# An attention slot in a new instruction order on all engines, with token rows and router logits from one run of matmuls

## The edit

Each of `slot`'s loops becomes a written list. The output token rows and the logits of one half of the tokens come from the same stationary yT: its moving operand is the identity beside the router's weights, 136 columns, and the two halves of the tokens go to the two shared banks. Before, y's rows came from four transposes and the logits from eight passes of eight columns. The w, u, q, k and v projections can be issued in two halves. Two scratch tiles of the expert plan share memory with a third.

```diff
-BANK = {..., "w": 0, "lg": 1, "y": 0, ...}
+BANK = {..., "w": 1, "lg": 1, "y": 0, ...}
...
-        wr_sb = sb_attention("wr_sb", [P, C, NE])
+        ident_wr = sb_attention("ident_wr", [P, C, P + NE])
...
+        for c in range(C):                                  # SyncE, once
+            sp.dma_start(ident_wr[:, c, (1 - c) * P:(1 - c) * P + NE], wr[c * P:(c + 1) * P, :]).then_inc(wr_in, 16)
+        for c in range(C):                                  # VectorE, once
+            dve.tensor_copy(ident_wr[:, c, c * NE:c * NE + P], ident[:, :]).then_inc(ident_copied, 1)
...
             def d_y(t, p):
-                b = begin("y", t)
+                banks_of = begin("lg", t), begin("y", t)
                 pe.wait_ge(drained[BANK["w"]], uses("w", t).value)
-                transposes(gen3[b], yT).then_inc(filled[b], 1)
-
-            def d_lg(t, p):
-                b = begin("lg", t)
-                pe.wait_ge(drained[BANK["w"]], uses("w", t).value)
-                for c in range(C):
+                for c, b in enumerate(banks_of):
                     for k in range(C):
-                        ins = pe.matmul(gen[b][:, c * NE:(c + 1) * NE], yT[:, k, c * P:(c + 1) * P], wr_sb[:, k, :],
-                                        start=(k == 0), stop=(k == C - 1))
-                ins.then_inc(filled[b], 1)
+                        ins = pe.matmul(gen[b][:, k * P:k * P + P + NE], yT[:, k, c * P:(c + 1) * P], ident_wr[:, k, :],
+                                        start=(k == 0), stop=(k == C - 1), skip_group_check=True)
+                    ins.then_inc(filled[b], 1)
...
             def choose(t, p):
-                dve.tensor_scalar(lg[:, :, :], gen[b][:, 0:C * NE]..., CLAMP, -CLAMP, ALU.min, ALU.max).then_inc(drained[b], 1)
+                for c, use in enumerate(("lg", "y")):
+                    b = BANK[use]
+                    dve.wait_ge(filled[b], uses(use, t).value)
+                    ins = dve.tensor_scalar(lg[:, c, :], gen[b][:, P:P + NE], CLAMP, -CLAMP, ALU.min, ALU.max)
+                ins.then_inc(lg_ready, 1)
...
             def ev_y(t, p):
                 act.wait_ge(y_out, (t * 16).value)
-                act.activation(y_tok[:, :, :], gen3[b], ACT.Copy).then_inc(drained[b], 1)
+                act.wait_ge(lg_ready, (t + 1).value)
+                for c, use in enumerate(("lg", "y")):
+                    b = BANK[use]
+                    act.activation(y_tok[:, c, :]..., gen[b][:, 0:C * (P + NE)]...[:, :, 0:P], ACT.Copy).then_inc(drained[b], 1)
```

More of the change, by code:

```diff
@@ L53 @@
 VW = 32
[L56 to L57 removed]
+BANK = {"xT": 0, "o2a": 1, "o2b": 0, "q": 1, "k": 0, "oT": 1, "w": 1, "lg": 1, "y": 0, "u": 1, "v": 0,
+        "maxT": 1, "rt": 1, "vT": 0}
 SLOT_USES = (("xT", 2), ("o2a", -1), ("o2b", -1), ("q", 2), ("k", 2), ("oT", -1), ("w", -1), ("lg", -1),
@@ L172, in adaln_moe @@
         past_jumps = sb("past_jumps", [P, BIGS, NE])
+        jobs_to = past_jumps[:, 0:NE, :]
+        over_bigs = past_jumps[:, 0:UNITS // 4, :].rearrange("p u e -> p (u e)").rearrange("p (e u) -> p e u", e=NE)
         over_units = past[:, 0:UNITS, :].rearrange("p u e -> p (u e)").rearrange("p (e u) -> p e u", e=NE)
@@ L299, in adaln_moe @@
         ident_ready = sem("ident_ready")
+        ident_copied = sem("ident_copied")
+        lg_ready = sem("lg_ready")
         rows_ready = sem("rows_ready")
@@ L500, in load_x, with store_part @@
                 sp.dma_start(s1_all[p][:, :], cond[bass.ds(t.value, 1), 0:D].to_broadcast([P, D])).then_inc(x_in[p], 16)
[L502 to L508, removed]
+            def store_part(t, p, n):
+                parts, first, third = ((qparts, q1_ready, q3_ready), (kparts, k1_ready, k3_ready))[n]
+                sp.wait_ge(first, (t + 1).value)
+                sp.wait_ge(third, (t + 1).value)
+                sp.dma_start(parts_rows[n, p].rearrange("c n m s -> m c n s"), parts[:, :, :, :])\
+                    .then_inc(parts_out[n], 16)
             def load_stack(t, p, half):
@@ L565, in pro @@
                 load_x(Count(2), 0)
-                store_parts(Count(1), 1)
+                store_part(Count(1), 1, 0)
+                store_part(Count(1), 1, 1)
                 load_stack(Count(1), 1, 0)
@@ L576, in slot @@
                 if has(s, 2):
-                    store_parts(s + 2, p)
+                    store_part(s + 2, p, 0)
+                if has(s, 3):
+                    copy_x(s + 3, 1 - p)
+                if has(s, 2):
+                    store_part(s + 2, p, 1)
+                if has(s, 2):
+                    load_stack(s + 2, p, 0)
                 if has(s, -1):
                     store_y(s - 1, 1 - p)
-                if has(s, 2):
-                    load_stack(s + 2, p, 0)
                 if has(s, 1):
@@ L690, in slot @@
                 if has(s, 2):
-                    split(s + 2, p)
+                    small_parts(s + 2, "q", qparts, qrest, q2_ready, q3_ready)
+                if has(s, 2):
+                    small_parts(s + 2, "k", kparts, krest, k2_ready, k3_ready)
                 if has(s, 3):
@@ L878, in ev_y @@
             def ev_y(t, p):
-                b = BANK["y"]
                 act.wait_ge(y_out, (t * 16).value)
-                act.wait_ge(filled[b], uses("y", t).value)
-                act.activation(y_tok[:, :, :], gen3[b], ACT.Copy).then_inc(drained[b], 1)
+                act.wait_ge(lg_ready, (t + 1).value)
+                for c, use in enumerate(("lg", "y")):
+                    b = BANK[use]
+                    act.activation(y_tok[:, c, :].rearrange("p (k n) -> p k n", k=C),
+                                   gen[b][:, 0:C * (P + NE)].rearrange("p (k n) -> p k n", k=C)[:, :, 0:P], ACT.Copy)\
+                        .then_inc(drained[b], 1)
             def ex_gap(t, p):
@@ L955, in slot @@
             def slot(s, p):
[L956 to L982, removed]
@@ new lines, in slot @@
+                if has(s, -1):
+                    ev_o(s - 1, 1 - p, 1)
+                if has(s, 2):
+                    ev_xT(s + 2, p)
+                if has(s, 0):
+                    exps(s, p, 0)
+                if has(s, 2):
+                    parts_free(s + 2, 0)
+                    first_part(s + 2, p, "q", WQ, qparts, q1_ready)
+                if has(s, 0):
+                    exps(s, p, 1)
+                if has(s, 0):
+                    exps(s, p, 2)
+                if has(s, 2):
+                    parts_free(s + 2, 1)
+                    first_part(s + 2, p, "k", WK, kparts, k1_ready)
@@ new lines, in slot @@
+                if has(s, -1):
+                    ev_oT(s - 1, 1 - p)
+                if has(s, 0):
+                    exps(s, p, 3)
+                if has(s, 0):
+                    exps(s, p, 4)
+                if has(s, 0):
+                    exps(s, p, 5)
+                if has(s, 0):
+                    exps(s, p, 6)
+                if has(s, -1):
+                    ev_y(s - 1, 1 - p)
+                if has(s, 0):
+                    exps(s, p, 7)
+                if has(s, 0):
+                    exps(s, p, 8)
@@ new lines, in slot @@
+                if has(s, -1):
+                    ex_gap(s - 1, 1 - p)
+                if has(s, 0):
+                    exps(s, p, 9)
+                if has(s, 0):
+                    exps(s, p, 10)
+                if has(s, 0):
+                    ev_u(s, p)
+                if has(s, 0):
+                    exps(s, p, 11)
+                if has(s, 1):
+                    ev_v(s + 1, 1 - p)
+                if has(s, 0):
+                    exps(s, p, 12)
+                if has(s, 0):
+                    exps(s, p, 13)
@@ L983, in slot @@
+                if has(s, 0):
+                    exps(s, p, 14)
+                if has(s, 0):
+                    exps(s, p, 15)
+                if has(s, 0):
+                    ev_o(s, p, 0)
+                if has(s, 2):
+                    ev_vT(s + 2, p)
                 for n in range(PIECES):
@@ L1184, in choose @@
             def choose(t, p):
[L1186 to L1189, removed]
+                for c, use in enumerate(("lg", "y")):
[3 more added lines that the diff above has]
+                ins.then_inc(lg_ready, 1)
             def choose_top(t, p):
-                b = BANK["lg"]
-                met = ahead(dve, uses("lg", t))
+                met = ahead(dve, t + 1)
                 dve.wait_ge(const_ready, CONSTANTS)
-                dve.wait_ge(drained[b], met)
+                dve.wait_ge(lg_ready, met)
                 for c in range(C):
@@ L1321, in slot @@
             def slot(s, p):
[L1322 to L1373, removed]
@@ new lines, in slot @@
+                if has(s, 1):
+                    maxima(s + 1, 1 - p, 0)
+                if has(s, 1):
+                    maxima(s + 1, 1 - p, 1)
+                if has(s, 2):
+                    ev_xT_low(s + 2, p)
+                if has(s, 1):
+                    maxima(s + 1, 1 - p, 2)
```

(264 more changed lines are left out.)

26 lines of the change are left out of this document (12 added, 14 removed).

## The program it belongs to

```python
x = x * s1[:, None, :]; x = (x - mu) * rsqrt(var + 1e-5)
q, k = heads((x @ Wq.T) * q_dc), heads((x @ Wk.T) * k_dc)
v_flat = (x @ Wv.T) * v_dc * s2
out = (softmax(q k^T * 16**-0.5) v) @ Ww.T * w_dc + (v_flat @ Wu.T) * u_dc   # y
logits = clip(y @ Wr, -CLAMP, CLAMP)            # 8 experts
top_v, top_i = top_k(logits, 2)                 # weights: softmax of the two
pos = running count of each expert; kept = pos < cap
ye = (silu(xe @ W1) * (xe @ W3)) @ W2           # per expert, kept tokens
return x + sum of weight * ye over the two experts
```

## The kernel as it stood

| quantity | value |
|---|---|
| time, median of three runs | 2115.86 us (2112.1 to 2118.91) |
| profiled execution, own time | 2117.75 us |
| profiled execution, span | 2116.0 us |
| granted TensorE clock, mean over the span | 0.976 |
| TensorE busy | 1990.9 us (94%) |
| TensorE weight loads busy | 1654.1 us (78%) |
| VectorE busy | 1427.3 us (67%) |
| ScalarE busy | 1112.8 us (53%) |
| GpSimd busy | 877.4 us (41%) |

### One profiled run, no edit

The page is one execution under the profiler, slowest core; times in us unless marked ns, Lnnn a source line. Parts: engine busy times, 40 slices in busy tenths (PEclk is TensorE's granted clock), DMA queues, the critical chain, the costliest instruction groups (busy, mean ns, idle before and its releaser), DMA issues.

```text
span 2116.0 us, 42885 instructions
## 1 busy us (share of the span) xinstructions
PE 1990.9 (94%) x14206; PEld 1654.1 (78%) x14206; DVE 1427.3 (67%) x3199; ACT 1112.8 (53%) x1979; POOL 877.4 (41%) x797
## 2 busy tenths in 40 slices
PE   5799999999999999669999999999999999999997
PEld 4577777767776776359898898988989889898896
DVE  6788888888888787546665666656666566565662
ACT  2455556655566555435555554545555455554552
POOL 3233333333333332235454553645536454364532
PEclk8899999999999999779999999999999999999998
DMA  3466655656665565033352232442415314134131
GB/s 114 119 131 126 134 131 129 125 129 134 128 132 129 133 133 154 13 137 100 91 195 81 33 121 57 101 143 37 137 36 162 84 33 144 23 101 142 28 86 20
DMA packets 144723, 221.48 MB, mean 105 GB/s; under 512 B 28455, under 2 KB 124332, under 8 KB 141392
## 3 DMA queue, kind: packets, MB, share of 16 engines
q1 hardware_dynamic: 106752, 110.23, 23.1%
q0 software_dynamic: 37840, 109.54, 18.9%
HBM read 223.69 MB, written 59.94 MB: 134 GB/s over the span
## 4 chain that ended last, share of the span: by engine, by line
PE 83%; DVE 5%; DMA 3%; issue 3%; ACT 3%; SPq 2%; POOL 0%; DVEq 0%; POOLq 0%; ACTq 0%
PE bank L1614 14%; PE bank L1615 14%; PE bank L1616 14%; PE bank L1860 6%; PE bank L1859 6%; PE bank L1858 6%; PE bank L1621 6%; PE bank L1682 5%; PE bank L1653 3%; PE bank L1670 3%; DMA kst<-parts_rows 2%; DVE mx L1136 2%; PE bank L1609 1%; PE bank L1800 1%; SPq L524 1%
## 5 line engine op out<-in xcount | busy, mean ns | idle before, releaser
L1401 DVE TENSOR_TENSOR hid<-sg,bank 128x512 f32<-128x512 f32 (+1 forms) x306 | 191.1, 625 | 418.0 <-PE bank L1616 375.6
L929 ACT ACTIVATE sg<-bank 128x512 f32<-128x512 f32 (+1 forms) x306 | 167.9, 549 | 493.9 <-PE bank L1616 492.6
L1614 PE MATMUL bank<-xeT_hi,w_lo 128*128 128x512 f32 (+1 forms) x1152 | 422.0, 366 | 4.3 <-DVE w_lo L1382 4.3
L1615 PE MATMUL bank<-xeT_lo,w_hi 128*128 128x512 f32 (+1 forms) x1152 | 421.3, 366 | 0.0
L1616 PE MATMUL bank<-xeT_hi,w_hi 128*128 128x512 f32 (+1 forms) x1152 | 420.8, 365 | 0.0
L857 ACT ACTIVATE probs<-bank 128x512 f32<-128x512 f32 x512 | 297.7, 605 | 220.8 <-PE bank L1670 220.6
L1136 DVE TENSOR_REDUCE mx<-bank 128x2 f32<-128x512 f32 x512 | 343.1, 688 | 67.0 <-PE bank L1653 51.8
L770 POOL DMA_INDIRECT out_x<-ye,tab x135 | 236.1, 1749 | 248.7 <-DVE ye L1420 216.1
L1382 DVE TENSOR_TENSOR w_lo<-w_raw,w_hi 128x1536 fp32r<-128x1536 f32 x180 | 315.4, 1754 | 13.3 <-ACT w_hi L911 13.2
L1858 PE MATMUL bank<-w_hi,hid_lo 128*128 128x256 f32 x1080 | 308.5, 286 | 0.4 <-DVE hid_lo L1409 0.3
L1860 PE MATMUL bank<-w_hi,hid_hi 128*128 128x256 f32 x1080 | 305.0, 282 | 0.0
(11 more groups left out here) (215 smaller groups left out, 3424.0 us busy)
## 6 DMA issues: line engine op xcount, KB each, us to landing
kst<-parts_rows SPq DMA_DIRECT2D x384, 64.0 KB, 2.5
parts_rows<-qparts SPq DMA_DIRECT2D x32, 384.0 KB, 3.1
parts_rows<-kparts SPq DMA_DIRECT2D x32, 384.0 KB, 2.7
qst<-parts_rows SPq DMA_DIRECT2D x64, 192.0 KB, 3.0
x_tok<-in_x SPq DMA_DIRECT2D x32, 256.0 KB, 5.2
out_x<-x_tok SPq DMA_DIRECT2D x32, 256.0 KB
qst<-parts_rows SPq DMA_DIRECT2D x64, 128.0 KB, 3.1
y_rows<-y_tok SPq DMA_DIRECT2D x32, 256.0 KB, 2.2
```

The lines of the kernel that those rows point to most:

```text
L1614: pe.matmul(dst, st_lo, mv_hi, start=start, stop=False)
L1615: pe.matmul(dst, st_hi, mv_lo, start=False, stop=False)
```

## Timing with the edit

The edit saved 1.2% of the run time.

| kernel | median | span profiled |
|---|---|---|
| before | 2116.83 us (2112.1 to 2118.91) | 2116.0 us |
| after | 2090.01 us (2088.98 to 2091.01) | 2088.7 us |

The ratio after to before is 0.9876, with a 95% interval of 0.9858 to 0.9894: 26.8 us less. Nearly all of it lies in attention: the last xn transpose of the stage starts at 805.5 us before and at 779.7 us after, 25.8 of the 27.3 us between the two profiled spans, and the first starts at 18.2 us in both.

The account below looks back on a forecast made before the run. TensorE was taken to bound attention; about 0.25 us of work saved and 0.7 us of idle recovered made 0.95 us a slot, times 32 slots 30 us, hence 2086 us, range 2052 to 2120 us.

Parts of the forecast that it names:

- What bounds the stage: Attention, 55 to 755 us: TensorE sets the pace, busy 661.7 of 700 us; VectorE follows with 560.8.
- The merged run: Router logits and y's transposes in each attention slot: eight passes of 136 columns, 1.0 us for 1.24, saving about 0.25 us.
- Half of the idle recovered: TensorE in each attention slot: half of the 1.38 us visible idle taken as recoverable, 0.7 us.
- the stacks loaded before y is stored: Loads in the attention slot: one reason given for recovering idle, with no size of its own.
- halved projections between score pairs: TensorE's projections in the attention slot: halves let exponentials and maxima overlap; no size of its own.
- the wait of the o transposes for xT_lo: Second half of the o transposes, same bank as xT_lo: the wait, 10.5 us in all, was expected to stay.
- The strongest way to the other side: Route counts in each slot: TensorE might stand 1.7 us more for VectorE's chosen rows, giving 2140 us; chance of slower 0.15.

## Review

### Why the prediction was right

The prediction gave 2086 us (2052 to 2120) and the kernel took 2090.01 us against 2116.83: a ratio of 0.9876 (0.9858 to 0.9894). The main cause of the 26.8 us is twofold. Some 7 to 10 us come from the merged run of matmuls, some 17 us from waits of TensorE that the new order covers with work. With the merge alone in the old order the ratio was 0.9969; with the order alone, separate logits and transposes, 0.9921. The order's part includes the w projection's move to the other shared bank, whose own share was not measured.

**What bounds the stage: right.** TensorE paced attention: the slot fell from 25.31 to 24.37 us, 0.94 us where the prediction had 0.95, and the last xn transpose of the stage started 25.8 us earlier. What follows it, with the expert stage, kept its length within 2 us. The prediction's 32 slots at 0.95 us made 30 us, 3 us more than measured. Not every slot gained: in the profiled kernel after, two took 27.59 and 25.97 us, with waits for a stack of 1.9 and 1.8 us.

**The merged run: right, slightly under.** The prediction priced the eight passes of 136 columns at 1.0 us and the saving at 0.25 us a slot. They took 0.93 us in place of 0.81 + 0.43 us, so the work saved was 0.31 us. In the old order the slot fell by 0.26 us, and giving it up in the new order cost 0.32 us. The Trainium skill's page Perfetto Trace Analysis, section Transposes, asks that logical transposes use the transpose and not a standard matmul. Here the measurement decides against that: yT has to be loaded for the logits anyway, and the identity's columns ride along.

**Half of the idle recovered: right in size, in part by luck.** The prediction took 0.7 us of the 1.38 us of visible idle in each slot. The half was a guess: no single wait was priced, and one of its two reasons was worth nothing. The order alone shortened the slot by 0.62 us (25.31 to 24.69), 16.7 us by ratio. By the starts, the hole ahead of the last values matmuls shrank from 0.41 to 0.11 us and the one ahead of the transposed maxima from 0.23 us to nothing.

**Which order did it: partly wrong.**
- The prediction named the stacks loaded before y is stored. With only SyncE's old order put back the ratio was 0.9866, the same as the whole change. That reason was worth nothing.
- It named halved projections between score pairs. With the k, w and u projections whole, each behind the score pair that lay between its halves, the ratio was 0.9914: the halves are worth about 8 us, among other things since the raw scores 13 then waited for VectorE's maxima 11, 0.29 us late.
- It missed the end of the slot. The change moved shifted 15 (the slot's last shifted scores) ahead of the value projection, so that the last exponential runs under 1.5 us of matmuls. With that one call put back the ratio was 0.9977, 21 us of the gain lost, and values 3 waited 12.6 us in all on the exponential. In the kernel before the same move alone gave 8.3 us.
- It said that the wait of the o transposes for xT_lo would stay. Its row fell from 10.5 to 3.5 us, but the chain behind it did not get shorter: the second half of the o transposes starts 2.07 us after the xn transpose before (299.78 - 297.71) and 2.02 us after it now (318.48 - 316.46). Two raw-score pairs stand in between both times, now both ahead of the first half, and part of the wait is now put down to maxima (5.0 us before, 8.7 us after). So the wait stayed in substance, as predicted, under another name.

**The strongest way to the other side did not come about.** The prediction feared that TensorE would stand at the route counts, moved ahead of the last shifted scores, until VectorE had their chosen rows. In the kernel after they had no wait: VectorE's chosen rows started at 312.50 and took 0.14 us, and the counts started at 313.20.

**The parts of the order do not add.** Putting shifted 15 back cost 21 us and whole projections 8 us, more than the order's 17 us together. With SyncE's order and whole projections ahead of the score pair nothing was left of the gain, not even the merge's (0.9999), though SyncE's order alone is worth nothing and the same projections behind the pair lose only 8 us. The trace of that run shows two holes. ScalarE had an exponential ahead of k's eviction, k's eviction came 1.0 us after k was complete (305.33 to 306.32), and TensorE then stood about 0.4 us longer ahead of the w projection than in the kernel after. And the last raw scores started 0.29 us late, behind maxima of VectorE, where the kernel after has no such hole. Together they are some 0.7 of the 0.90 us by which the slot grew. The Trainium skill's page TensorE: Matmul & The Clock Gate, section Architectural detail: the array is 16× 32×32, not 1× 128×128, calls ScalarE's and VectorE's queues strict FIFO; this trace agrees, the eviction waited behind an exponential though its input was there. No run moved the k, w or u projection alone. The new end of the slot given to TensorE alone, in the kernel before, was worth 5.1 us, as the transposes of the maxima then waited 0.29 us in each slot for the last of these.

### What to carry to other kernels

Where several engines work from fixed lists, look for the short tail that one engine must produce and another must consume (here the last exponential), and put independent work of the bounding engine, 1.5 us in this case, between the two. Change the lists of all engines together: one group of shifted scores issued behind a projection and not ahead of it gave back 21 of 26 us, and three projections ahead of their score pairs and not around them, with SyncE's old order, all of it. Where two outputs need the same stationary operand, put their moving operands side by side and stream once.

### What the hardware showed that was not expected

A pass of 8 columns is hardly cheaper than one of 136: eight passes of 8 columns took 0.81 us (0.101 us each), eight of 136 columns 0.93 us (0.116 us each), and eight of 256 columns 1.73 us (0.216 us each, the u projection before, 312.64 to 314.37). Scaling the 256-column pass by columns would have put the 8-column pass at 0.007 us. The eight loads of the stationary yT were busy 0.97 us in the run of 8 columns and 1.00 us in that of 136; that they set the floor is likely, but no run shows it.
